# VectorE makes both rests of the reset state before it waits for the new rows, in all units

### What is the reference?

```python
h = x
for _ in range(3):
    a_in = einsum('nm,bmd->bnd', adj, h)
    a_out = a_in                                  # same matrix
    av = concat([a_in, a_out], -1)
    z  = sigmoid(av @ w3.T + w3_b + h @ u3.T + u3_b)
    r  = sigmoid(av @ w4.T + w4_b + h @ u3.T + u3_b)
    hv = tanh(av @ w5.T + w5_b + (r * h) @ u5.T + u5_b)
    h = (1 - z) * h + z * hv
out = layernorm(x + h)
```

### What was edited?

In units 3 and 4 VectorE issues `reset_rest` for both halves right behind the two `reset_state`, ahead of the first sum (which waits for `hn_sent`); until now the first rest stood behind the second sum and the second behind the third. Units 1 and 2 keep their order: G and the last plain unit are both 2, so that `adjacency_sums_rest(1)` runs where it ran.

```diff
                 if u < PLAIN:
                     for k in range(K):
                         state_rest(u, 1 - graph(u), k)
-                if u < PLAIN:
-                    for k in range(K):
-                        reset_rest(u, k)
+                for k in range(K):
+                    reset_rest(u, k)
                 if u + 1 < PLAIN:
                     plain_rows_rests(u)
-                elif u < PLAIN:
+                else:
                     first_sums_of_nodes(u)
                     second_sum_of_nodes(u)
                     third_sum_of_nodes(u)
                     rows_ahead_rests(u)
+                if u == G:
                     adjacency_sums_rest(1)
-                else:
-                    first_sums_of_nodes(u)
-                    second_sum_of_nodes(u)
-                    reset_rest(u, 0)
-                    third_sum_of_nodes(u)
-                    reset_rest(u, 1)
-                    rows_ahead_rests(u)
                 for k in range(K):
                     keep(u, k)
```

### What did one profiled run look like?

One profiled execution on the slowest core, in us unless ns is written; L12 is line 12 of the kernel. 1 busy time (PEld: TensorE's weight loads), 2 busy tenths in 40 slices (PEclk: granted clock), 3 DMA queues, 4 the chain that ended last, 5 costly groups with the idle time before them and its releaser, 6 DMA issues.

```text
span 133.7 us, 1848 instructions; the slowest of 8 cores (131.3 to 133.7 us)
## 1 busy us (share of the span) xinstructions
PE 124.3 (93%) x646; PEld 104.8 (78%) x646; DVE 100.3 (75%) x202; ACT 75.3 (56%) x147; POOL 13.3 (10%) x21
## 2 busy tenths in 40 slices
PE   6989999999899999999999999999997999999660
PEld 6957767888588888888898886898884898998650
DVE  0437589979838589869999629999619997479871
ACT  4225445698352953872976257966426943565751
POOL 2000000000000000000000000053000000075950
PEclk9999999999999999999999999999999999999999
DMA  4998981000335004420004330005320005500044
GB/s 147 184 292 271 339 278 65 0 0 0 107 107 102 0 5 125 135 56 0 0 0 113 87 119 0 0 0 157 99 63 0 0 2 157 157 5 0 0 157 157
DMA packets 11112, 11.65 MB, mean 87 GB/s; under 512 B 864, under 2 KB 9184, under 8 KB 11104
## 3 DMA queue, kind: packets, MB, share of 16 engines
q1 hardware_dynamic: 11104, 11.54, 29.3%
HBM read 7.87 MB, written 3.67 MB: 86 GB/s over the span
## 4 chain that ended last, share of the span: by engine, by line
PE 34%; DVE 23%; DMA 19%; issue 8%; ACT 5%; SPq 5%; POOL 4%; POOLq 1%; DVEq 0%; ACTq 0%
DMA xt<-in_x_t 9%; DMA hn<-bounce 6%; PE ps_r L538 4%; PE ps_agg L420 4%; DMA bounce<-v 4%; PE ps_r L544 4%; PE ps_r L546 3%; PE ps_r L545 3%; PE ps_v L544 3%; DVE ht L1130 3%; SPq L318 3%; PE ps_v L546 3%; PE ps_v L545 3%; DVE ht_rest L950 2%; PE ps_r L550 2%
## 5 line engine op out<-in xcount | busy, mean ns | idle before, releaser
L544 PE MATMUL ps_r<-a_head,w_head 128*128 128x512 f32 (+1 forms) x52 | 18.7, 359 | 0.6 <-DVE a_rest L950 0.6
L546 PE MATMUL ps_r<-a_head,w_rest 128*128 128x512 f32 (+1 forms) x52 | 18.6, 357 | 0.0
L545 PE MATMUL ps_r<-a_rest,w_head 128*128 128x512 f32 (+1 forms) x52 | 18.5, 357 | 0.0
L790 ACT ACTIVATE r<-ps_r,bias 128x512 f32<-128x512 f32 (+1 forms) x14 | 8.8, 627 | 12.2 <-PE ps_r L546 12.2
L1107 DVE TENSOR_TENSOR rh<-r,ht 128x512 f32<-128x512 f32 (+1 forms) x10 | 6.7, 672 | 7.4 <-ACT r L790 7.4
L544 PEld LDWEIGHTS ps_r<-a_head,w_head 128*128 128x128 f32 x52 | 9.8, 189 | 2.6 <-issue 1.0
L362 POOL TENSOR_TENSOR xt<-xt,ht 128x512 f32<-128x512 f32 x2 | 3.0, 1482 | 87.1 <-DVE ht L1130 87.1
L546 PEld LDWEIGHTS ps_r<-a_head,w_rest 128*128 128x128 f32 x52 | 9.8, 189 | 1.4
L545 PEld LDWEIGHTS ps_r<-a_rest,w_head 128*128 128x128 f32 x52 | 9.8, 189 | 1.3
L801 ACT ACTIVATE z<-ps_r,bias 128x512 f32<-128x512 f32 (+1 forms) x14 | 8.6, 624 | 1.7 <-PE ps_r L546 1.7
L538 PE MATMUL ps_r<-ht_rest,u_head 128*128 128x512 f32 x24 | 9.5, 396 | 0.0
(11 more groups left out here) (158 smaller groups left out, 323.7 us busy)
## 6 DMA issues: line engine op xcount, KB each, us to landing
bounce<-v SPq DMA_DIRECT2D x10, 256.0 KB, 2.6
hn<-bounce SPq DMA_DIRECT2D x20, 128.0 KB, 2.9
rows_raw<-in_rows SPq DMA_DIRECT2D x3, 512.0 KB, 8.9
w_raw<-in_w_t SPq DMA_DIRECT2D x3, 512.0 KB, 12.4
xt<-in_x_t SPq DMA_DIRECT2D x2, 512.0 KB, 12.8
u_raw<-in_u_t SPq DMA_DIRECT2D x2, 256.0 KB, 11.8
out<-rows_raw SPq DMA_DIRECT2D x1, 512.0 KB, 3.4
out<-hn SPq DMA_DIRECT2D x2, 256.0 KB, 2.2
```

The lines of the kernel that those rows point to most:

```text
L544: nc.tensor.matmul(out_, whole, head[:, k, nodes], start=first, stop=False, skip_group_check=joins)
L545: nc.tensor.matmul(out_, whole, rest[:, k, nodes], start=False, stop=False, skip_group_check=joins)
L546: return nc.tensor.matmul(out_, low, head[:, k, nodes], start=False, stop=last, skip_group_check=joins)
L790: nc.scalar.activation(r[:, o, nodes], ps_r[:, o, nodes], ACT.Sigmoid, bias=bias[:, 1, o:o + 1]).then_inc(r_ready, 1)
```

### What were the times without the change?

| | us |
|---|---|
| time, median of 2 runs (134.86 to 134.96) | 134.91 |
| the profiled execution's own time | 135.48 |
| its span, slowest core (7) | 133.7 |
| spans of the other cores | 131.3 to 132.5 |
| TensorE matmul busy | 124.3 (93%) |
| VectorE busy | 100.3 (75%) |
| ScalarE busy | 75.3 (56%) |
| GpSimd busy | 13.3 (10%) |
| mean granted TensorE clock, all cores | 0.990 to 1.000 |

### What was predicted before the run?

TensorE was taken to bound units 3 and 4; 0.43 and 1.32 us, 1.75 together, were cut to 1.5 us on this core and 1.3 us off the time: 133.6 us, range 132.8 to 134.5.

### Did it help?

The kernel now needs 0.7% less time.

| | before | after |
|---|---|---|
| time, median (range) | 134.85 us (134.05 to 136.5, 12 runs) | 133.95 us (133.31 to 135.74, 13 runs) |
| ratio | | 0.993, 95% interval 0.9903 to 0.9956 |
| span of the profiled execution, slowest core | 133.7 us (core 7) | 131.9 us (core 4) |
| spans of the other cores | 131.3 to 132.5 us | 130.0 to 131.9 us |

The change took 0.9 us off (0.6 to 1.3 by the interval). Some executions of a kernel are slower as a whole; the ratios leave them out, and a ratio need not be the quotient of the two medians beside it.

The account below looks back on a forecast made before the run.

Parts of the forecast that it names:

- The rests fit into VectorE's idle time in front of the rows: Units 3 and 4: VectorE idles 1.95 and 2.86 us before its first sum; two rests of 0.69 us fit there.
- TensorE's six candidate passes shrink to 1.38 us in both units: Units 3 and 4, first candidate output: six steps of 0.23 us, 1.38 us, instead of 1.81 and 2.70 us.
- That is worth 0.43 us in unit 3 and 1.32 us in unit 4, 1.75 together: TensorE's gain from the shorter candidate passes in units 3 and 4, if nothing else then holds it.
- Not all arrives, since ScalarE and VectorE move only by 0.4 us a unit: ScalarE's last head, gates, tanh and new state move about 0.4 us; TensorE can run ahead by its slack.
- the 0.7 us of slack: TensorE's slack before the rests of the aggregate, about 0.7 us, by which it can run ahead of ScalarE's work.
- The third sum comes 0.6 us earlier, and so the heads behind it: VectorE's third sum of nodes comes one rest, 0.6 us, earlier; ScalarE's last head of sums moves about 0.4 us.
- The rival: Last unit's VectorE work slows beside GpSimd's sum, early rows delay sums: 0.6 us net, 135.5 us; no separate chance given.

### Why was the prediction right, and which step was mis-sized?

The kernel became 0.9 us faster, 133.95 us against 134.85 (ratio 0.993, interval 0.9903 to 0.9956), where 1.3 us was forecast. **The cause** is that in units 3 and 4 VectorE's two rests of the reset state no longer wait for the landing of the new rows. Before, TensorE waited for these rests, and the rests stood behind VectorE's wait for the rows; from unit 3's landing on, everything up to unit 4's reset gate took a fixed 12.83 to 12.90 us on all eight cores. After, it took 12.36 to 12.39 us where rows landed late, and elsewhere TensorE ran through without a wait (16.38 us from unit 3's first reset product). The rows themselves landed no earlier in unit 3 (4.24 us against 4.21 us after that product).

- *The rests fit into VectorE's idle time in front of the rows.* Right on the slowest core: they took 1.46 us together, and 1.1 to 1.3 us of idle time were left behind them. In unit 4 they did not fit on two of the eight cores, where the rows had landed before the rests were done.
- *TensorE's six candidate passes shrink to 1.38 us in both units.* Right, 1.36 us on every core. With the change in unit 3 alone or unit 4 alone they shrank to that on every core in that unit; in the other they stayed longer wherever rows landed late.
- *That is worth 0.43 us in unit 3 and 1.32 us in unit 4, 1.75 together.* **This is the mis-sized term.** It was read on the slowest core of one execution (135.48 us, 0.6 us over the median), where the rows of unit 4 happened to land last of all. Over the eight cores the passes were too long by 0.65 us in unit 3 and 0.38 us in unit 4, 1.03 together; the four of them whose rows landed early in unit 4 had nothing to gain there. That the forecast of 1.3 us was still near is in part luck: it was 1.75 us cut down by a judgement of how little arrives.
- *Not all arrives, since ScalarE and VectorE move only by 0.4 us a unit.* The mechanism was right: the transpose that ends the new state came 0.42 us earlier after the landing. Of 0.65 us at the end of unit 3's passes, 0.36 us was left at unit 4's gate. TensorE met two new waits, for ScalarE's copy of a block product (0.18 us by the profile, 0.34 us in steps) and for the aggregate's rest (0.25 us in steps). But the 0.7 us of slack before that rest holds only for the gate behind unit 4, where the way from a late landing shortened from 12.82 us or more to 12.15 us. Before the gate behind unit 3 there was 0.1 us or less: the rest was done 0.17 to 0.25 us before TensorE read it, against 0.15 us where TensorE waited for it.
- *The third sum comes 0.6 us earlier, and so the heads behind it.* It came 0.48 us earlier (1.26 us after the landing instead of 1.74), and it is needed, not only a bound. With the rests early but spare operations of the same size left among the sums, the gate came 12.80 us after the landing instead of 12.37. With the sums early but both rests behind them it came 13.04 us after it, later than before. So where rows are late in unit 3, taking the rests out of TensorE's way alone brings 0.06 us, moving the sums alone brings nothing, and both together 0.5 us; the change works because it moves both.
- *The rival: earlier products collide with GpSimd's sums, and rows land before the rests are done.* Both happen, and their net effect is small. In the last unit one VectorE product was drawn out beside GpSimd on four of eight cores before and on three after, and from unit 5's reset gate to the end both kernels took about the same, 17.86 and 17.79 us in the mean of the cores. Rows landed before unit 4's rests were done on two cores here, and the next gate still came at TensorE's own 18.67 us from the last one; in a second trace of the same kernel it was six cores, and at most 0.11 us.

The sum of the limits gives the measured size. An estimate: take the landings of the trace before and let each next gate stand at TensorE's own distance (16.38 us in unit 3, 18.67 us from gate to gate in unit 4) or at the landing plus the late limit (12.37 and 12.15 us), whichever is later. That takes off 0.46 us in unit 3 and 0.32 us in unit 4, 0.78 us in the mean of the cores; the traces' ends lie 0.77 us apart (54.06 and 53.29 us).

What stays open is the size in other executions. In a second comparison the same two kernels gave 0.997 (0.9938 to 1.0001), the intervals overlap with the first one, and the change in one unit alone gave 0.9976 and 0.997. A kernel with both rests behind the sums, which makes unit 3 no faster, gave 0.9976 too, so these ratios don't divide the gain between the units. The traces suggest how early the rows land as the reason for the smaller gain, but one execution each doesn't show it.

### What carries over to other kernels?

In an engine's queue, work whose inputs are ready goes in front of a wait for a transfer, as far as it fits into the idle time there; what it is worth is the smaller of two terms, the wait that it ends on the busiest engine and the advance of the second longest way behind the same transfer. Where two ways are tied, test each half alone: here neither half alone gave more than 0.06 us of the 0.5 us in the unit with the tie. And where every core's transfer lands at its own time, a wait's price is read over all cores; the slowest core of one trace shows the worst draw.

### What did the runs show of the hardware?

- Distances are stiff where landings are not. In the kernel before, from landing to gate eight cores agreed within 0.07 us, while the landings themselves (from unit 3's first reset product) spread from 3.89 to 4.75 us in one execution, and from 3.48 to 5.60 us in another.
- A VectorE product of two 128x512 tiles took 0.69 us alone and 1.81 us when it started 0.05 us behind a GpSimd sum of the same shape, which ran from 85.39 to 86.69 us; it ended at 87.25. The Trainium skill says in "Perfetto Trace Analysis", under "Optimizing Scalar/DVE Operations", that GpSimd and VectorE share a read port of the SBUF. That agrees with this row, which ends 0.56 us after the sum.
